# A graph layer on one core: windows of their own for the tiles of the scatter sweep, and an earlier schedule of the products x W_gnn

**Profile.** The page is one execution under the profiler, slowest core; times in us unless marked ns, Lnnn a source line. Parts: engine busy times, 40 slices in busy tenths (PEclk is TensorE's granted clock), DMA queues, the critical chain, the costliest instruction groups (busy, mean ns, idle before and its releaser), DMA issues.

```text
span 220.7 us, 3344 instructions
## 1 busy us (share of the span) xinstructions
PE 200.7 (91%) x1147; PEld 158.3 (72%) x1147; DVE 152.1 (69%) x336; ACT 98.9 (45%) x236; POOL 34.2 (15%) x71
## 2 busy tenths in 40 slices
PE   2444599999999998999999999999999999999993
PEld 1334486777777666888888888778886788776882
DVE  7997998999999963424236995969834896264322
ACT  7867999999877513233221002261223630132100
POOL 6520000000000005999000000490000000000000
PEclk9999999999999999999999999999999999999999
DMA  5930510000000500040000000000000002200022
GB/s 166 386 110 0 159 37 0 3 0 1 3 0 17 177 0 1 4 157 33 0 3 0 0 1 0 3 0 0 0 0 0 3 0 95 95 3 0 1 95 95
DMA packets 5969, 9.11 MB, mean 41 GB/s; under 512 B 1344, under 2 KB 1728, under 8 KB 5952
## 3 DMA queue, kind: packets, MB, share of 16 engines
q1 hardware_dynamic: 5808, 8.83, 11.9%
q10 hardware_dynamic: 144, 0.07, 0.1%
HBM read 6.80 MB, written 2.10 MB: 40 GB/s over the span
## 4 chain that ended last, share of the span: by engine, by line
PE 84%; DVE 12%; ACT 1%; issue 1%; DVEq 0%
PE bank L593 20%; PE bank L719 20%; PE bank L684 13%; PE bank L649 10%; PE bank L805 10%; PE bank L712 3%; DVE statn L935 2%; PE bank L749 2%; DVE stats L962 2%; DVE moving L983 2%; PE bank L790 1%; DVE wgl L948 1%; DVE onehot L925 1%; PE bank L619 1%; PE bank L760 1%
## 5 line engine op out<-in xcount | busy, mean ns | idle before, releaser
L684 PE MATMUL bank<-moving,statn 128*128 128x288 bf16 (+5 forms) x384 | 44.9, 263 | 5.0 <-DVE moving L983 5.0
L684 PEld LDWEIGHTS bank<-moving,statn 128*128 128x128 bf16 x384 | 30.4, 105 | 19.2 <-issue 9.2
L459 ACT ACTIVATE statn<-onehot,w_res 128x128 bf16<-128x128 bf16 x128 | 39.3, 399 | 0.7 <-DVE onehot L925 0.3
L719 PE MATMUL bank<-hwh,aTh 128*128 128x512 f32 x64 | 26.1, 407 | 1.0 <-DVE aTl L900 1.0
L900 DVE TENSOR_TENSOR aTl<-bank,aTh 128x512 fp32r<-128x512 f32 x16 | 10.5, 688 | 22.2 <-ACT aTh L388 22.2
L719 PE MATMUL bank<-hwl,aTh 128*128 128x512 f32 x64 | 25.1, 393 | 0.0
L719 PE MATMUL bank<-hwh,aTl 128*128 128x512 f32 x64 | 24.9, 390 | 0.0
L976 DVE TENSOR_TENSOR adj<-adj,bank 128x288 f32 (+5 forms) x53 | 19.3, 365 | 3.9 <-PE bank L684 2.6
L935 DVE TENSOR_TENSOR statn<-onehot,w 128x1024 bf16<-128x1024 bf16 x32 | 21.6, 682 | 0.1
L388 ACT CAST aTh<-bank 128x512 fp32r<-128x512 f32 x16 | 8.9, 587 | 23.2 <-PE bank L712 23.2
L983 DVE TENSOR_TENSOR moving<-iota_win,col 128x1152 bf16<-128x1152 bf16 (+4 forms) x25 | 16.7, 673 | 0.5 <-issue 0.5
(11 more groups left out here) (158 smaller groups left out, 381.2 us busy)
## 6 DMA issues: line engine op xcount, KB each, us to landing
x_sb<-in_x_dram SPq DMA_DIRECT2D x8, 256.0 KB, 7.4
out_dram<-y_sb SPq DMA_DIRECT2D x8, 256.0 KB, 2.0
stage<-in_L_gnn_W_dram SPq DMA_DIRECT2D x1, 1024.0 KB, 7.5
stage<-in_L_ffn_W_dram SPq DMA_DIRECT2D x1, 1024.0 KB, 5.5
biasb<-in_L_gnn_bias_dram SPq DMA_DIRECT2D x1, 256.0 KB, 5.0
dst_i<-in_dst_dram ACTq DMA_DIRECT2D x1, 64.0 KB, 2.2
src_i<-in_src_dram SPq DMA_DIRECT2D x1, 64.0 KB, 2.0
ew<-in_edge_weight_dram SPq DMA_DIRECT2D x1, 64.0 KB, 2.3
```

The source lines that it names most:

```text
L459: ins = act.activation(statn[:, b % 3, 2, i, :], onehot[:, b, i, :], ACT.Copy, scale=w_res[:, 1, b * BT + i:b * BT + i + 1])
L684: ins = pe.matmul(bank[2 + g % HB][:, 0:win * SH], statn[:, q % 3, part, t % BT, :], moving[:, t % MR, 0:win * SH], start=part == 0 and t ...
L719: ins = pe.matmul(abank(("gnn", t))[:, :], a[:, cb, s * P:(s + 1) * P], bb[:, cb, :], start=first and m == 0, stop=last and m == 2)
```

**Starting point.**

| what | before |
|---|---|
| time, median of 3 runs | 223.84 us (222.55 to 224.1) |
| profiled execution: time, span | 222.46 us, 220.7 us |
| granted TensorE clock | 1.00 |
| TensorE busy | 200.7 us (91%), 1147 matmuls |
| VectorE busy | 152.1 us (69%) |
| ScalarE busy | 98.9 us (45%) |
| scatter matmuls (line 684) | 384, 44.9 us |
| adds into `adj` (line 976) | 53, 19.3 us |
| window comparisons (line 983) | 25, 16.7 us |

**Reference program.**

```python
# 1024 nodes, 512 features, 16384 edges; src is random, dst is sorted (1024 * u**2)
n = layernorm(x)
hw = n @ W_gnn
x = x + relu(segment_sum(edge_weight[:, None] * hw[dst], src, 1024) + bias)
n = layernorm(x)
tw = routing_weights(n)                  # 4 groups of 4 experts, 2 of each kept
x = x + sum(tw[:, e] * ((silu(n @ W1[e]) * (n @ W3[e])) @ W2[e]) for e in range(16))
```

**Modification.** A block is now described by tiles in a group, a step and a width in columns. Tile i of a group has a range of its own, `step * i` columns into the group's window and `w` columns wide, where before all tiles of the group had the whole window. Groups of 4 go on to block 13, groups of 2 remain in blocks 14 and 15, so there are 35 groups instead of 53. Where ranges overlap, a matmul of the first pass is cut in two: the columns that an earlier tile has already written, and the fresh ones. Each tile's base is now a tile of its own (`base_t`), and the test whether all edges lie in their ranges is made with it, as is the sweep that follows if they do not. The products x W_gnn are assigned to the blocks in halves, some blocks take a whole one, the last product's first half stands in block 14, and the seventh product is taken apart in block 15.

```diff
-SHAPE = [(8, 8), (8, 16), (8, 24), (4, 20)] + [(2, 16)] * 2 + [(2, 20)] * 2 + [(2, 24)] * 2 + [(2, 32)] * 2 + [(2, 36)] * 4
-GROUPS = [(b * BT + i, k, w) for b, (k, w) in enumerate(SHAPE) for i in range(0, BT, k)]
+SHAPE = [(8, 0, 40), (4, 0, 72), (4, 8, 80), (4, 16, 88), (4, 24, 112), (4, 32, 112), (4, 32, 144), (4, 48, 136),
+         (4, 56, 152), (4, 56, 176), (4, 64, 184), (4, 72, 224), (4, 80, 216), (4, 88, 224), (2, 88, 184), (2, 96, 208)]
+GROUPS = [(b * BT + i, k, s * (k - 1) + w) for b, (k, s, w) in enumerate(SHAPE) for i in range(0, BT, k)]
...
-CHUNK = [BT if w <= 20 else BT // 2 for _, w in SHAPE]
+CHUNK = [BT if w <= 160 else BT // 2 for _, _, w in SHAPE]
...
-        NORMALIZE = {1: [0, 1], 3: [2, 3], 5: [4], 7: [5], 9: [6], 11: [7]}
+        NORMALIZE = {1: [0, 1], 3: [2, 3], 5: [4], 7: [5], 8: [6], 10: [7]}
...
-            hw_round(6)
...
-            BETWEEN = {1: [(0, None), (1, None)], 3: [(0, i) for i in range(6)] + [(2, None)]}
-            for t in range(1, NT - 1):
-                BETWEEN[2 * t + 2] = [(t, 0), (t, 1), (t, 2)] + ([(t + 2, None)] if t + 2 < NT else [])
-                BETWEEN[2 * t + 3] = [(t, 3), (t, 4), (t, 5)]
+            HALVES = {3: [(0, 0), (0, 3)], 4: [(1, 0)], 5: [(1, 3)], 6: [(2, 0)], 7: [(2, 3)], 8: [(3, 0), (3, 3)],
+                      9: [(4, 0)], 10: [(4, 3)], 11: [(5, 0), (5, 3)], 12: [(6, 0)], 13: [(6, 3)], 14: [(7, 0)]}
+            TRANSPOSED = {1: [0, 1], 3: [2], 4: [3], 6: [4], 8: [5], 9: [6], 11: [7]}
...
-                        ins = pe.matmul(bank[2 + g % HB][:, 0:win * SH], statn[:, q % 3, part, t % BT, :],
-                                        moving[:, t % MR, 0:win * SH], start=part == 0 and t == t0,
-                                        stop=part == 2 and t == t0 + size - 1)
+                        first, fresh = (t - t0) * step, w - step if part == 0 and t > t0 and step else w
+                        for a, b in ((0, fresh), (fresh, w)):
+                            if a < b:
+                                ins = pe.matmul(bank[2 + g % HB][:, first + a:first + b], statn[:, q % 3, part, t % BT, :],
+                                                moving[:, t % MR, a:b], start=part == 0 and t == t0,
+                                                stop=part == 2 and t == t0 + size - 1)
...
-            for sixth in range(6):
+            for sixth in range(3, 6):
                 x_product(NT - 1, sixth)
...
-                                ALU.min).then_inc(S["based"], 1)
+                                ALU.min).then_inc(S["base_ready"], 1)
...
+                v.tensor_tensor(base_t[:, t0:t1].rearrange("p (g i) -> p g i", i=size),
+                                shift[:, t0:t1].rearrange("p (g i) -> p g i", i=size),
+                                base8[:, g0:g1].unsqueeze(2).broadcast_to([P, g1 - g0, size]), ALU.add)\
+                 .then_inc(S["based"], 1)
...
+            for i in range(1, len(BY_SIZE)):
+                group_bases(i)
             parts(1, 0)
             move(1)
             parts(1, 1)
-            for i in range(1, len(BY_SIZE)):
-                group_bases(i)
...
-            hw_rest(6)
```

More of the change, by code:

```diff
@@ L33 @@
 LAST = [GROUP_OF[b * BT + BT - 1] for b in range(NB)]
-WMAX = max(w for _, w in SHAPE)
-WC = WMAX * SH
-NKW = N // WMAX + 1
+WA = max(w for _, _, w in GROUPS)
+WM = max(w for _, _, w in SHAPE)
+NKW = (NC - SH + SH - 1) // WM + 1
 MR = 16
-CHUNK = [BT if w <= 20 else BT // 2 for _, w in SHAPE]
+CHUNK = [BT if w <= 160 else BT // 2 for _, _, w in SHAPE]
 CHUNKS = [(b * BT + i, CHUNK[b]) for b in range(NB) for i in range(0, BT, CHUNK[b])]
@@ L62 @@
 BY_SIZE = runs(lambda u: u[1])
-BY_WINDOW = runs(lambda u: u[2])
 def gnn_ffn(nc, x, src, dst, edge_weight, w_gnn, bias_gnn, w_r, b_r, w_gate, b_gate, w1, w3, w2, out):
@@ L83, in gnn_ffn @@
         KB = 1024
-        adj_at = region("adj_region", 34048)
-        adj = at("adj", [P, NC + WC], F32, adj_at)
+        adj_at = region("adj_region", 34 * KB)
+        adj = at("adj", [P, NC + WA], F32, adj_at)
         xTh = at("xTh", [P, 2, K, HT * P], F32R, adj_at)
@@ L98, in gnn_ffn @@
         gated = at("gated", [P, K, HT * P], F32, aT_at + 16 * KB)
-        hist_at = region("hist_region", 27 * KB)
+        hist_at = region("hist_region", 26 * KB)
         statn = at("statn", [P, 3, 3, BT, P], BF16, hist_at)
-        moving = at("moving", [P, MR, WC], BF16, hist_at + 18 * KB)
+        moving = at("moving", [P, MR, WM], BF16, hist_at + 18 * KB)
         gTh = at("gTh", [P, K, HT * P], F32R, hist_at)
@@ L137, in gnn_ffn @@
         iota_lo = sb("iota_lo", [P, P], BF16)
-        iota_win = sb("iota_win", [P, WC], BF16)
+        iota_win = sb("iota_win", [P, WM], BF16)
         tie = sb("tie", [P, G, G], F32)
@@ L145, in gnn_ffn @@
         tmax_row = sb("tmax_row", [1, ET], F32)
-        span = sb("span", [1, ET], F32)
         spanm = sb("spanm", [1, 1], F32)
-        wrow = sb("wrow", [1, ET], F32)
-        kwin = sb("kwin", [1, NKW + 1], F32)
+        missm = sb("missm", [1, 1], F32)
+        kwin = sb("kwin", [1, NKW], F32)
         nwin = sb("nwin", [1, 1], F32)
@@ L157, in gnn_ffn @@
         w_res = sb("w_res", [P, 2, ET], F32)
-        offs_t = at("offs_t", [1, ET], I32, hw_at + 28 * KB)
         stats = sb("stats", [P, NT, 6], F32)
@@ L171, in gnn_ffn @@
         gp = sb("gp", [P, NGR, G], F32)
-        gt = sb("gt", [P, NGR, G, G], F32)
-        eq = sb("eq", [P, NGR, G, G], F32)
+        gt_at = region("gt_region", 1280)
+        gt = at("gt", [P, NGR, G, G], F32, gt_at)
+        shift = at("shift", [P, ET], F32, gt_at)
+        base_t = at("base_t", [P, ET], F32, gt_at + 512)
+        eq_at = region("eq_region", 1536)
+        eq = at("eq", [P, NGR, G, G], F32, eq_at)
+        wrow = at("wrow", [1, ET], F32, eq_at)
+        miss = at("miss", [1, 2, ET], F32, eq_at + 512)
+        span_at = region("span_region", 512)
+        span = at("span", [1, ET], F32, span_at)
+        offs_t = at("offs_t", [1, ET], I32, span_at)
         rank = sb("rank", [P, NGR, G], F32)
@@ L185, in gnn_ffn @@
                    hw_ready hw_hi hw_lo split_hi split_lo nbody_done
-                   edge_copied w1_done parts_done onehot_done based offs_done spanned norm_ready stat_done rest_done
+                   edge_copied w1_done parts_done onehot_done c_shift base_ready based offs_done spanned norm_ready stat_done rest_done
                    mov_ready grp_done add_done g_shift g_in g_rest g_out g_add
@@ L205, in gnn_ffn @@
         LO = [u for u in T if u != "base" and u[0] != "lgT"]
[L208 to L218, removed]
+        ROUND = {2: [("x", 0), ("x", 1)], 4: [("x", 2), ("hw", 0)], 5: [("x", 3)], 6: [("hw", 1)], 7: [("x", 4)],
+                 8: [("hw", 2)], 9: [("hw", 3), ("x", 5)], 10: [("x", 6)], 11: [("hw", 4)], 12: [("x", 7), ("hw", 5)],
+                 14: [("hw", 6)]}
+        TAKE = {2: [("x", 0), ("x", 1)], 5: [("hw", 0), ("x", 2)], 6: [("x", 3)], 7: [("hw", 1)], 8: [("x", 4)],
+                9: [("hw", 2)], 10: [("hw", 3), ("x", 5)], 11: [("x", 6)], 12: [("hw", 4)], 13: [("hw", 5), ("x", 7)],
+                15: [("hw", 6)]}
         TAKEN = [u for q in sorted(TAKE) for u in TAKE[q]]
-        NORMALIZE = {1: [0, 1], 3: [2, 3], 5: [4], 7: [5], 9: [6], 11: [7]}
+        NORMALIZE = {1: [0, 1], 3: [2, 3], 5: [4], 7: [5], 8: [6], 10: [7]}
         A = [("gnn", t) for t in range(NT)]
@@ L305, in _ @@
                    allow_small_or_imprecise_dtypes=True).then_inc(S["c_iota"], 1)
-            g.iota(iota_win[:, :], pattern=[[1, WC]], base=-WC // 2, channel_multiplier=0,
+            g.iota(iota_win[:, :], pattern=[[1, WM]], base=-WM // 2, channel_multiplier=0,
                    allow_small_or_imprecise_dtypes=True).then_inc(S["c_iota"], 1)
+            for b, (k, s, _) in enumerate(SHAPE):
+                g.iota(shift[:, b * BT:(b + 1) * BT], pattern=[[0, BT // k], [s, k]], base=0, channel_multiplier=0,
+                       allow_small_or_imprecise_dtypes=True).then_inc(S["c_shift"], 1)
             g.memset(tie[:, :, :], 1.0).then_inc(S["c_tie0"], 1)
@@ L311, in _ @@
             for i in range(AM):
-                a, b = ADJ_A + i * (NC + WC - ADJ_A) // AM, ADJ_A + (i + 1) * (NC + WC - ADJ_A) // AM
+                a, b = ADJ_A + i * (NC + WA - ADJ_A) // AM, ADJ_A + (i + 1) * (NC + WA - ADJ_A) // AM
                 g.memset(adj[:, a:b], 0.0).then_inc(S["c_adj"], 1)
-            for g0, g1 in BY_WINDOW:
-                g.memset(wrow[:, GROUPS[g0][0]:GROUPS[g1 - 1][0] + GROUPS[g1 - 1][1]], float(SH * GROUPS[g0][2])).then_inc(S["c_kwin"], 1)
-            g.iota(kwin[:, :], pattern=[[WC, NKW + 1]], base=-WC, channel_multiplier=0,
+            for b, (_, _, w) in enumerate(SHAPE):
+                g.memset(wrow[:, b * BT:(b + 1) * BT], float(w - SH)).then_inc(S["c_kwin"], 1)
+            g.iota(kwin[:, :], pattern=[[WM, NKW]], base=1 - SH, channel_multiplier=0,
                    allow_small_or_imprecise_dtypes=True).then_inc(S["c_kwin"], 1)
```

(85 more changed lines are left out.)

**Outcome.** Run time went down by 1.1%.

The kernel takes 221.41 us (221.31 to 221.81, 6 runs) against 224.09 us (222.55 to 225.18, 6 runs) of the kernel before: ratio 0.9887, 95% interval 0.9853 to 0.9922. The forecast was 220.8 us.

The account below looks back on a forecast made before the run. TensorE, without a gap from about 28 us to the sweep's end, was taken as the bound: -6.2 (fewer columns) + 4.3 - 1.6 + 0.2, about -3.3 us; 3.0 off 223.84 us gave 220.8 us, range 218.8 to 222.9 us.

Parts of the forecast that it names:

- the switches between groups: In the sweep, 20 fewer scatter groups spare the slow step from a scatter group to the next product: minus 1.6 us.
- Narrow matmuls do not go on getting cheaper: From block 3 on, unsplit matmuls of 88 and 112 columns and above and some 74 extra pieces give back 4.3 us.
- a floor of 58 ns for each matmul and piece: Estimated least time of a narrow scatter matmul, behind the 4.3 us given back; at 80 ns the kernel takes 226 us.
- moves into a stretch that is full as well, so I give it nothing: The half product leaving the tail after the sweep (3.21 us with 14 matmuls) enters a full stretch: no gain counted.
- should buy almost nothing: In the sweep from about 28 us, VectorE's 35 adds instead of 53 and narrower comparisons gain almost nothing, TensorE having no gap.

**Why the prediction was right or wrong.**

The time (221.41 us) lay near the forecast of 220.8 us, but that is luck. What the forecast reckoned for narrow matmuls and for the switches between groups was about 3 us too dear, what the new schedule costs was about 3 us too cheap, and a third thing, the clock, was not thought of.

**The main cause.** The narrow ranges gain and the new schedule of products takes most of it back. At a recorded clock of 0.998 to 1.00 the kernel before spans 220.7 us, with the ranges alone about 216.0 us, with the whole change 219.6 us; with the schedule alone, on the wide windows, 221.7 us. So the ranges are worth 4.7 us by themselves, and the schedule takes back 3.6 of them. The profiles tell the same without the clock: in the second column below, the time from the first scatter group of block 4 to the end of the products behind the sweep, the clock is recorded as 1.00 throughout in each of them. The first column is block 3.

| kernel | block 3, us | from block 4 on, us |
|---|---|---|
| before | 4.95 | 53.4 |
| the schedule alone | 6.6 | 54.4 |
| the narrow ranges alone | 6.3 | 47.6 |
| the whole change | 6.9 | 50.7 |
| the whole change, ScalarE's work made lighter | 6.1 | 50.3 |
| the whole change, two half products moved one scatter group later | 6.0 | 48.3 |

From block 4 on the ranges are worth 5.8 us, and the schedule takes back 3.1 of them. Most of that loss is two waits. ScalarE stores the rounded part of a product's result, TensorE subtracts it in the PSUM bank, and ScalarE stores the remainder; a later product uses the same bank. The first halves of two such products (4 and 6) were put right behind the subtraction, and TensorE, in order, stands still until ScalarE has stored the remainder: 1.51 and 1.25 us from the subtraction to the product, where a matmul whose bank is free follows in 0.31 us, with a further wait for VectorE behind the second. Moving these two halves behind the next scatter group brings back 2.4 of the 3.1 us (in spans, 216.7 us, 2.9 of the 3.6 us). The other 0.7 us is about what the profile of that kernel shows for the extra subtraction of the seventh product (0.3 us) and for block 15, whose 28 matmuls take 2.40 us without products between them and 1.96 us with; no run took these two apart. On the wide windows the schedule costs only 1.0 us: their groups have two tiles where the narrow ranges have four, and such a group stands between the first subtraction and its product (a wait of 0.26 us).

**"Narrow matmuls do not go on getting cheaper": wrong.** The forecast took a floor of 58 ns for each matmul and piece, worked out from 24 matmuls of 64 columns at 8.1 us of the kernel before, which took 1.7 us, and gave back 4.3 us for it. That row shows a slow clock and not a floor. By their single starts in the trace its matmuls come 53 ns apart, which is 0.83 ns a column, with two pauses (0.18 and 0.07 us) between its passes. In the group behind it matmuls of 128 columns start 107 ns apart, twice the 53 ns that they take at 33.7 us:

```profile
10.63 2.74 PE L684 MATMUL bank<-moving,statn 128*128 128x128 bf16 x24 [0.84 <-DVE moving L983]
```

At full clock 12 matmuls of 112 columns cut into 15 take 0.62 us, where the columns alone at 0.417 ns make 0.56 us; from blocks of 152 columns on there is no surcharge. The switch was mis-sized too: the forecast took 1.6 us off for 20 fewer groups. Of the 5.8 us that the narrow ranges alone save from block 4 on, 5.5 are their fewer columns (a sum of 552 less, times 24 matmuls, at 0.417 ns). Floor and switches, which the forecast had at 4.3 - 1.6 = 2.7 us of loss over blocks 3 to 15, come to 0.3 us of gain there. The Trainium skill, "TensorE: Matmul & The Clock Gate", section "Wait — 56ns, not 53.3ns?", puts the least distance between matmul starts at about 25 ns. The trace agrees: the closest starts in the profile after are 25 ns apart, and 15 pieces of 8 to 80 columns came 33 ns apart on average (25.75 to 26.25 us).

**The half product "moves into a stretch that is full as well, so I give it nothing": half right.** The shorter tail gains nothing: with the two halves moved the span is still 0.7 us longer than with the ranges alone. What was missed is that the move has a price. The forecast counted TensorE's work and not what each moved matmul waits for. The place matters too: with the two halves moved and this half product in block 15 in place of block 14 the span was 1.0 us longer than with the two halves moved alone, and TensorE waited 1.25 us for a comparison of VectorE.

**VectorE's relief "should buy almost nothing": held where the schedule was the old one.** With the narrow ranges alone TensorE has no gap from block 4 to the end of the sweep, and its fewer columns are 5.5 of the 5.8 us. Of ScalarE the forecast said nothing. With 2.2 us less ScalarE work between 40 and 55 us the span fell by 0.8 us (0.4 us of it from block 4 on in the profiles), and both waits stayed, at 0.77 us each.

**The clock was not thought of.** The two traces of the kernel before have a recorded clock of 1.00, but they are of the less common kind: of 36 executions with a record, 28 have 0.969 to 0.992 and take 223.7 to 225.2 us, 8 have 1.00 and take 222.4 us. After the change five of six have 0.998 to 1.00; of the 16 executions of its four variants with narrow ranges nine have. Where the clock falls in the common executions of the kernel before was not seen, as none was traced. In the traced run with the schedule alone it was 0.50, 1.2 in place of 2.4 GHz, between about 29.3 and 32.7 us, and block 3 took 1.6 us more than in the traces of the kernel before; the spans of that kernel at 0.992 and at 1.00 also lie 1.6 us apart, so the place may be the same. TensorE had been nearly idle (0.1 us busy) from 26 to 28 us ahead of that fall, but it is as idle there in both traces of the kernel before, where the clock did not fall. The narrow ranges do not escape the slow clock: in every trace with them block 3 took 5.9 to 6.9 us, most of it at the pace of 1.2 GHz (the last section shows how this is read), where 4.95 us less the columns saved there (0.7 us) would make an estimated 4.2 us at full clock. So the whole change is worth 2.7 us from block 4 on, and its profile loses 2.0 of them again in block 3 against the traces of the kernel before.

**What to carry to other kernels.**

When work is moved forward on an in-order engine, write down for each moved instruction which bank or buffer it reuses and which round trip frees it, and keep one group of other work in between; here two half products without it cost 2.4 of the 5.8 us that the narrow ranges gain from block 4 on. Time the parts of a combined change apart: the whole was 1.1 us better in span, and one part alone 4.7 us. Take the price of small instructions from single starts in a full stretch, and compare it with a known matmul of the same stretch to see at which clock it ran.

**What the runs showed of the hardware that was not expected.**

In all five traces with narrow ranges the first product matmuls of block 3 come 0.43 us apart instead of 0.23 us, the pace of 1.2 GHz for 512 columns, whether the row of that time shows a clock of 0.50 or of 1.00. The run with the ranges alone, timeline and then one stretch of it:

```profile
29.24 0.63 PE L658 MATMUL bank<-wgh,nTl 128*128 128x512 f32 x1
29.67 0.63 PE L658 MATMUL bank<-wgl,nTh 128*128 128x512 f32 x1
...
32.49 0.39 PE L658 MATMUL bank<-wgh,nTl 128*128 128x512 f32 x1
32.72 0.39 PE L658 MATMUL bank<-wgl,nTh 128*128 128x512 f32 x1
```

```profile
29.00:30.00 1.00, 1.00 (x3) 0.81 (x3) 1.00 (x3) 1.00 (x5) 0.00 (x0) 1.00 0.00 0
```

The same stretch of the whole change's profile has the same pace at a recorded 0.50:

```profile
29.00:30.00 1.00, 1.00 (x3) 0.81 (x3) 1.00 (x3) 1.00 (x4) 0.00 (x0) 0.50 0.00 0
```

The trace holds the reason: its record of the clock begins at a first rise, and a row shows the time ahead of it as 1.00. The first entry stands at 23.0 and 23.3 us in the two traces of the kernel before, at 22.5 us with the schedule alone, at 23.2 us in the profile after the change, and at 31.1 to 32.0 us in the other four with narrow ranges. The pace doubles just there: in the kernel before, matmuls of 192 columns start 160 ns apart up to 23.2 us and 83 ns apart from 23.3 us. Where entries stand, the pace fits them: in the profile after the change 0.50 is recorded from 26.6 to 33.4 us, and the matmuls of products come 0.43 us apart up to 33.3 us and 0.23 us apart from 33.6 us. So a mean clock of 1.00 says nothing of the time ahead of the first entry, and the distance of equal matmuls tells the pace there. The Trainium skill, "TensorE: Matmul & The Clock Gate", section "Seeing it yourself", warns that the recorded clock events can be unreliable; in these traces the recorded events agree with the pace, and it is the stretch without any that misleads.
